# Fused cross-attention and product-key expert FFN: the start of the pipeline reordered around the loading and splitting of the expert matrices

## Chip, core and metric

One core of a Trainium2 chip. The metric is the device time of one execution, in microseconds (us). The kernel is one program for 16 batches; nothing is measured but its whole time.

## What is computed

Inputs: x and a context, each 16 batches of 256 tokens of 256 features (f32). Cut to what matters:

```
h   = x + softmax(causal(layernorm(x) Wq (ctx Wk)^T / 16)) (ctx Wv)
n   = layernorm(h);  z = rmsnorm(n) * norm_w
for each of 8 heads: two queries from z (ffn_w_q), each against 64 keys
    top 8 of each half, top 8 of the 64 sums  ->  expert number i1*64 + i2, score fs
wd, wu = expert_down[number], expert_up[number]      (4096 experts, 256 features)
out = h + sum over 64 picks of gelu(z . wd) * relu(fs) * wu
```

The kernel doesn't gather the picked experts. It multiplies z with all 4096 rows of expert_down, applies GELU, multiplies with a mostly empty weight matrix S (experts by tokens, built from the picks by one-hot products), and multiplies the result with expert_up.

## The kernel before, in words

**Tiling.** 128 partitions; a batch is two token tiles of 128. The 4096 experts are 32 tiles of 128. To keep precision with f16 products, each of expert_down (turned, `down_t`), expert_up (`up`), the keys (`keys_q`), z (`z16`) and the weighted hidden values (`w_hi`, `w_lo`) is stored as a high f16 part and a low f16 remainder. Keys and query weights are multiplied together once into a matrix of 1024 columns, so the similarities (`sims`) are z times that matrix.

**Passes and slots.** Each engine runs the same loop: passes `it` = 0 to 18, each with 16 slots `k`. Pass `it` holds the front of batch `it` (attention, normalising, sims, search of the top 8), the picks of batch `it`-1, the dense part (products with all experts) of batch `it`-2, and the output of batch `it`-3. The order on each engine is that of the program text; semaphores alone tie the engines. The dense part begins with pass 2. Passes 0 and 1 have none, and between passes 0 and 1 stands the stage `experts`.

**The front on VectorE.** Before pass 0 it takes the moments of the first x and normalises it. In a pass: slot 2 takes the largest scores (L851, L853); slot 6 adds attention to x (L868), takes the moments of the next batch's x (`x_moments`, L677, which waits for its load) and of h (L650, L654); slot 7 takes the inverse roots by Newton steps and normalises h (L565); slot 9 makes the low part of z (L891); slot 10 normalises the next x; slots 12 to 15 search (`search`, L702 the indices, L704 the values). The picks stand in slots 0 to 4 (`best_sums` L714 and L720, `best_numbers` L728, `find_keys`, `encode`), the one-hot groups in slots 7 to 14 (`one_hot`: hot_a L796, hot_j L800, hot_b L805), the product with S in each slot (`times_weight`, L819). Helper `ts` is L565, whatever it computes. TensorE does the front's turns and products in slots 0 to 5 (L1057, q L1076, scores L1083 and L1085, v L1091, L1097, attention L1103), z's turn in slot 8, the sims in slots 10 to 13 (L1119); ScalarE copies each out of PSUM (`copy`, L416).

**Loads (SP, one queue).** In this order: attention wq and wk, x of batch 0, ctx of batch 0, wv, two halves of the keys, ffn_wq (2 MB), norm_w as a column (`norm_col`, L329) and as a row on every partition (`norm_row`), expert_down and expert_up. The last two are four transfers of 2 MB (L315), each to 64 partitions in rows of 1 KB:

```
for w, src, semaphore in ((down_in, expert_down, down_loaded), (up_in, expert_up, up_loaded)):
    for a in range(2):
        weight(w[a * NKEY : (a + 1) * NKEY],
               src.rearrange("(i j2 jp) d -> jp i j2 d", j2=NE, jp=2)[a], semaphore)
```

Only then comes the loop over passes: `load_ctx(it+1)` (L345), which waits for slot 3 of TensorE's front, and `load_x(it+1)` (L340), which waits for x1 of the batch before; ahead of both the store of batch `it`-3 (L350).

**Setup of the expert matrices.** `down_in` and `up_in` share the memory of S (`s_all`).
- Norm: GpSimd multiplies `down_in` by `norm_row` in four chunks of eight tiles (L390), when both halves of expert_down are there, and takes the largest key over the partitions (L388) ahead of the fourth.
- Scales: VectorE, slot 6 of pass 0, `keys()` (L576): largest key (L579), largest of the first half of `up_in` (L617), the key's scale, largest of the first down chunk by expert (L597), low part of the keys (L590). Slot 8, `down_scales()`: the other three chunks and the experts' scales (power of two). Slot 12, `up_largest(1)`. ScalarE makes the keys' high part in slot 5 (L523), after it evicts the keys (L520).
- Split of expert_down, the stage `experts(0)` after pass 0: ScalarE scales each tile (L548, 32 times), TensorE turns groups of 4 tiles, one half of the features each, through all 8 PSUM banks (L972), ScalarE writes the high part (L554, 16 times), VectorE the low part (L644, 16 times). VectorE computes the common scales first (all_max, s_scale, out_scale); TensorE waits for the whole before pass 1.
- Split of expert_up: GpSimd scales all of it (L399), then in pass 1, slots 5 to 12, ScalarE makes the high part in eight pieces (L538) and GpSimd the low part (L404). TensorE waits for it before pass 2.

Expert number i1*64 + i2 lies on partition i1 + 64*(i2 mod 2), tile i2 // 2; `encode` (L766) computes that pair for the one-hot vectors.

## Time and profile before

| | us |
|---|---|
| median of 3 runs (lowest, highest) | 1248.16 (1247.35, 1249.68) |
| profiled execution, its time | 1250.31 |
| its span, first to last instruction | 1248.5 |
| mean granted TensorE clock in it | 0.952 of full |

Busy in the span: TensorE 1114.5 us (89%), its weight loads 923.8 (74%), VectorE 1055.5 (85%), ScalarE 839.6 (67%), GpSimd 57.5 (5%). A busy share says nothing of which engine is waited for; the timeline of an engine does, which lists its instructions by start, with the idle time ahead of one in brackets and what ended it. A time that is the difference of two starts holds the issue gaps as well, and overlapping starts of successive instructions, so it is the one to add up.

### The profile page before, as it was taken

What the parts mean: (1) busy time and instruction counts of PE and PEld (TensorE: products, weight loads), DVE (VectorE), ACT (ScalarE), POOL (GpSimd) and SP (SyncE); (2) the same over time, 40 slices, a digit from 0 to 9 for tenths busy, and PEclk for the clock granted to TensorE, in tenths of its full rate; (3) what the DMA queues carried; (4) which work ended last, traced back from release to release, by engine and by line L of the source; (5) the groups of instructions that cost most, each with busy time, mean ns of one, the idle gap of its engine ahead of it and who ended that gap; (6) DMA issues with size and microseconds to landing.
All of it is one profiled execution on the core that took longest, in us unless ns stands there. A gap on an engine that the chain in (4) does not pass through costs nothing.

```text
span 1248.5 us, 30557 instructions
## 1 busy us (share of the span) xinstructions
PE 1114.5 (89%) x11848; PEld 923.8 (74%) x11848; DVE 1055.5 (85%) x3863; ACT 839.6 (67%) x1664; POOL 57.5 (5%) x33
## 2 busy tenths in 40 slices
PE   7006449999999999999999999999999999998998
PEld 5004337888888888888888888888888888887887
DVE  1099898989989898989898998989898989899732
ACT  2007257777777777777777777777777777776775
POOL 1424240000000000000000000000000000000000
PEclk9557679999999999999999999999999999999999
DMA  9900000000000000000000000000000000000000
GB/s 232 184 0 1 17 1 18 2 27 2 27 2 1 27 2 27 2 27 2 27 2 27 2 27 2 2 27 2 27 2 27 2 27 2 11 1 11 2 10 9
DMA packets 25808, 26.46 MB, mean 21 GB/s; under 512 B 1216, under 2 KB 25664, under 8 KB 25664
## 3 DMA queue, kind: packets, MB, share of 16 engines
q1 hardware_dynamic: 25664, 24.52, 8.1%
q8 instruction: 93, 1.52, 0.5%
q14 instruction: 51, 0.42, 0.1%
HBM read 20.32 MB, written 4.19 MB: 20 GB/s over the span
## 4 chain that ended last, share of the span: by engine, by line
PE 64%; DVE 18%; ACT 8%; issue 5%; SPq 4%; DMA 1%; ACTq 0%; DVEq 0%
PE bank L1006 21%; PE bank L988 12%; PE bank L1038 9%; PE bank L990 6%; PE bank L1119 6%; PE bank L1012 3%; DVE hot_a L796 3%; SPq L315 3%; DVE hot_b L805 2%; PE bank L1076 2%; PE bank L1103 2%; ACT bank L439 2%; ACT L504 1%; PE bank L1083 1%; PE bank L1057 1%
## 5 line engine op out<-in xcount | busy, mean ns | idle before, releaser
L1006 PE MATMUL bank<-z,down_t 128*128 128x256 f16 x3072 | 379.5, 274 | 8.5 <-ACT w_lo L429 8.5
L988 PE MATMUL bank<-up,w_hi 128*128 128x256 f16 x2048 | 349.7, 273 | 1.9 <-DVEq L839 1.9
L1006 PEld LDWEIGHTS bank<-z,down_t 128*128 128x128 f16 x3072 | 292.6, 98 | 65.9 <-ACT w_lo L429 20.4
L439 ACT ACTIVATE bank<-bank,gelu_scale 128x256 f32<-128x256 f32 x512 | 207.7, 444 | 175.6 <-PE bank L1006 173.2
L990 PE MATMUL bank<-up,w_lo 128*128 128x256 f16 x1024 | 279.5, 273 | 0.0
L819 DVE TENSOR_TENSOR bank<-bank,s_all 128x512 f32<-128x512 f32 x256 | 177.5, 693 | 88.5 <-ACT bank L439 83.2
L988 PEld LDWEIGHTS bank<-up,w_hi 128*128 128x128 f16 x2048 | 199.6, 98 | 49.8 <-issue 2.1
L481 ACT ACTIVATE s_all<-bank,s_scale 128x512 f32<-128x512 f32 x256 | 161.9, 684 | 81.8 <-PE bank L1038 80.8
L422 ACT ACTIVATE w_hi<-bank 128x512 f16<-128x512 f32 x256 | 154.9, 605 | 32.1 <-DVE bank L819 31.6
L1038 PE MATMUL bank<-hot_b,hot_a 128*128 128x64 f16 x4096 | 143.7, 195 | 29.4 <-DVE hot_b L805 25.4
L1038 PEld LDWEIGHTS bank<-hot_b,hot_a 128*128 128x128 f16 x4096 | 138.4, 99 | 39.0 <-DVE hot_b L805 33.5
L805 DVE TENSOR_TENSOR hot_b<-hot_j,weights_t 128x2048 f16<-128x2048 f16 x128 | 158.6, 1239 | 4.4
L796 DVE TENSOR_TENSOR hot_a<-codes_t,col 128x2048 f16<-128x2048 f16 x128 | 157.2, 1228 | 2.2 <-PE bank L1038 2.1
L429 ACT ACTIVATE w_lo<-bank 128x512 f16<-128x512 f32 x256 | 153.0, 598 | 1.0 <-PE bank L1012 1.0
L990 PEld LDWEIGHTS bank<-up,w_lo 128*128 128x128 f16 x1024 | 100.2, 98 | 11.8
L1119 PE MATMUL bank<-keys_q,z 128*128 128x512 f16 x384 | 96.1, 389 | 7.4 <-DVE z L891 7.4
L1012 PE MATMUL bank<-w_hi,minus 128*128 128x512 f16 x256 | 97.3, 380 | 4.0 <-ACT w_hi L422 3.3
L702 DVE FIND_INDEX8 top_at<-top,sims 128x8 uint16<-128x64 f32 x512 | 100.1, 219 | 0.0
L704 DVE MAX8 top<-sims 128x8 f32<-128x64 f32 x512 | 67.8, 210 | 0.7 <-ACT sims L416 0.4
L1057 PE MATMUL bank<-ident,normed 128*128 128x128 f32 x128 | 20.7, 286 | 53.4 <-DVE normed L565 53.4
L1119 PEld LDWEIGHTS bank<-keys_q,z 128*128 128x128 f16 x384 | 34.1, 100 | 40.8 <-issue 11.4
L800 DVE TENSOR_TENSOR hot_j<-codes_t,col 128x512 f16<-128x512 f16 x128 | 57.4, 449 | 0.0
(125 smaller groups left out, 1087.3 us busy)
## 6 DMA issues: line engine op xcount, KB each, us to landing
x_in<-in_x SPq DMA_DIRECT2D x16, 256.0 KB, 3.2
q_t<-in_ctx SPq DMA_DIRECT2D x16, 256.0 KB, 3.1
s_all<-in_L_ffn_expert_down SPq DMA_DIRECT2D x2, 2048.0 KB, 23.3
s_all<-in_L_ffn_expert_up SPq DMA_DIRECT2D x2, 2048.0 KB, 32.4
out_dram<-x SPq DMA_DIRECT2D x16, 256.0 KB, 2.2
up<-in_L_ffn_w_q SPq DMA_DIRECT2D x1, 2048.0 KB, 10.5
up<-in_L_ffn_keys SPq DMA_DIRECT2D x2, 256.0 KB, 5.9
up<-in_L_xattn_w_q SPq DMA_DIRECT2D x1, 256.0 KB, 2.9
```

Source lines behind the costliest of these rows:

```text
L422: nc.scalar.activation(w_hi[:, n % WBUF].rearrange("p e t -> p (e t)"), h_ps[n % HBUF][:], ACT.Copy).then_inc(w_hi_ready, 1)
L429: nc.scalar.activation(w_lo[:, n % WBUF].rearrange("p e t -> p (e t)"), h_ps[n % HBUF][:], ACT.Copy).then_inc(w_lo_ready, 1)
L439: g = nc.scalar.activation(tile, tile, ACT.Gelu, scale=gelu_scale[:, 2 * k + e : 2 * k + e + 1])
L481: s = nc.scalar.activation(tiles[:, :, :, at : at + HG], s_ps[half][:].rearrange("p (n t j) -> p t j n", t=NT, n=HG), ACT.Copy, scale=s_sc ...
L796: hot.add(nc.vector.tensor_tensor(hot_a[:, g % 2].rearrange("p t (c e) -> p t c e", e=2), every(0, P), pairs(col[:]).unsqueeze(1).to_broad ...
L805: nc.vector.tensor_tensor(hot_b[:, g % 2].rearrange("p t q (z c) -> p t (q z) c", z=NT), hot_j[:].unsqueeze(2).to_broadcast(runs), weights ...
L819: nc.vector.tensor_tensor(tile, tile, s_all[:, of % 2, 2 * j : 2 * j + 2, :].rearrange("p e t -> p (e t)"), ALU.mult).then_inc(w_ready, 1)
L988: mm(acc[t], w_hi[:, (n - UP_LAG) % WBUF, e, cols], up[:, 2 * j + e, part, :], start=(j == 0 and e == 0 and t == 0 and part == 0), stop=Fa ...
L990: u = mm(acc[t], w_lo[:, (n - UP_LAG) % WBUF, e, cols], up[:, 2 * j + e, 0, :], start=False, stop=last, skip_group_check=True)
L1006: h = mm(h_ps[n % HBUF][:, e * NTOK : (e + 1) * NTOK], down_t[:, gp, a, j * P : (j + 1) * P], z16[:, (it + 1) % 3, zp, a, :], start=(e == ...
L1038: m = mm(o, hot_a[:, g % 2, i, :], hot_b[:, g % 2, i, part, :], start=(part == 0), stop=(part == 1))
L1119: m = mm(f_ps[c][:, :], z16[:, b % 3, zp, a, t * P : (t + 1) * P], keys_q[:, kp, a, c * BANK : (c + 1) * BANK], start=(j == 0), stop=(j == ...
```

## The change

- SP loads x of batch 1 directly behind ctx of batch 0, and in pass `it` loads x of batch `it`+2. x has one semaphore for even and one for odd batches.
- Both expert matrices come in four pieces each of 1 MB (eight tiles), on all 128 partitions, in rows of 8 KB; each has its own semaphore. Expert e now lies on partition e // 32, tile e mod 32, and `encode` computes that pair, in as many instructions as before.
- GpSimd's multiplications and subtractions go. norm_w is applied when a turned group is evicted, where the features are partitions: `norm_scale` is norm_col times the inverse of twice a power of two from the largest of norm_w (`norm_scales`, six steps and a reduction), and that power enters gelu_scale and the largest of down.
- The stage `experts` of pass 0 goes. Scaling, turning (`turn_down`) and both evictions (`high_down`, `low_down`) of the eight groups are put into slots: on ScalarE scaling in slots 10 and 13 of pass 0, high parts from slot 13 of pass 0 to slot 2 of pass 1; on TensorE groups 0 to 5 in slot 13 of pass 0, groups 6 and 7 in slots 0 and 1 of pass 1; on VectorE by LOW_DOWN. Six PSUM banks are used instead of eight, so group q waits for `low_down(q-3)`.
- `keys()` moves behind the normalising of h (slot 7); the largest of expert_up is taken in four pieces, two there and two in slot 9.
- expert_up: scale joined to the high part on ScalarE (slots 3, 4, 6, 7 of pass 1), low part on VectorE by LOW_UP.

```diff
+    UP_AT = {3: (0, 1), 4: (2, 3), 6: (4, 5), 7: (6, 7)}
+    TURNED = 6
+    LOW_DOWN = {(0, 13): 0, (0, 14): 1, (0, 15): 2, (1, 0): 3, (1, 1): 4, (1, 2): 5, (1, 3): 6, (1, 4): 7}
+    LOW_UP = {5: (0, 1, 2, 3), 8: (4, 5), 9: (6, 7)}
...
             sp.dma_start(ctx_in[:], ctx[0].rearrange("(t p) d -> p t d", p=P)).then_inc(ctx_loaded, 16)
+            load_x(1)
             weight(wv[:], halves(attn_wv), wv_loaded)
...
+            for w, src, semaphores in ((down_in, expert_down, down_loaded), (up_in, expert_up, up_loaded)):
+                for i in range(NCHUNK):
+                    weight(w[:, chunk(i)], src.rearrange("(p j) d -> p j d", j=NE)[:, chunk(i)], semaphores[i])
...
                     load_ctx(it + 1)
-                    load_x(it + 1)
+                    if it + 2 < NBATCH:
+                        load_x(it + 2)
...
-                nc.gpsimd.tensor_tensor(down_in[:, tiles], down_in[:, tiles],
-                                        norm_row.unsqueeze(1).to_broadcast([P, NE // NCHUNK, D]),
-                                        ALU.mult).then_inc(down_normed, 1)
...
-            nc.gpsimd.tensor_tensor(up_in, up_in, up_scale.unsqueeze(1).to_broadcast([P, NE, D]),
-                                    ALU.mult).then_inc(up_scaled, 1)
...
-                nc.gpsimd.tensor_tensor(up[:, tiles, 1, :], up_in[:, tiles], up[:, tiles, 0, :],
-                                        ALU.subtract).then_inc(up_lo_ready, 1)
...
+                        if it == 0 and k == 10:
+                            for q in range(2):
+                                scale_down(q)
                         if 10 <= k < 14:
...
                             copy(sims[:, i // 2, (i % 2) * BANK : (i % 2 + 1) * BANK], f_ps[i % 2][:])
+                            if it == 0 and i == 0:
+                                scale_down(2)
+                            if it == 0 and i == 3:
+                                for q in range(6):
+                                    high_down(q)
+                                    scale_down(q + 3)
+                    if it == 1 and k in (1, 2):
+                        high_down(k + 5)
...
+            def high_down(q):
+
+                for a in range(ND):
+                    g = q * ND + a
+                    act.wait_ge(down_turned, g + 1)
+                    nc.scalar.activation(down_t[:, 0, a, q * BANK : (q + 1) * BANK], down_bank(g)[:], ACT.Copy,
+                                         scale=norm_scale[:, a : a + 1]).then_inc(down_hi_ready, 1)
...
+            def low_up(i):
+
+                tiles = slice(i * NE // NG, (i + 1) * NE // NG)
+                dve.wait_ge(up_hi_ready, i + 1)
+                nc.vector.scalar_tensor_tensor(up[:, tiles, 1, :], up_in[:, tiles], up_scale, up[:, tiles, 0, :],
+                                               ALU.mult, ALU.subtract).then_inc(up_lo_ready, 1)
...
             def keys():
 
+                down_largest(0)
                 dve.wait_ge(keys_raw_ready, 2 * ND)
...
-                up_largest(0)
+                down_largest(1)
+                down_largest(2)
                 dve.wait_ge(key_max_shared, 1)
...
-                down_largest(0)
+                down_largest(3)
+                down_scales()
                 dve.wait_ge(keys_hi_ready, 1)
...
+                up_largest(0)
+                up_largest(1)
...
+            def low_down(q):
+
+                for a in range(ND):
+                    g = q * ND + a
                     cols = slice(q * BANK, (q + 1) * BANK)
                     dve.wait_ge(down_hi_ready, g + 1)
-                    nc.vector.tensor_tensor(down_t[:, 1, a, cols], bank[g % 8][:], down_t[:, 0, a, cols],
-                                            ALU.subtract).then_inc(down_lo_ready, 1)
+                    nc.vector.scalar_tensor_tensor(down_t[:, 1, a, cols], down_bank(g)[:], norm_scale[:, a : a + 1],
+                                                   down_t[:, 0, a, cols], ALU.mult,
+                                                   ALU.subtract).then_inc(down_lo_ready, 1)
...
-                        if isinstance(it, int) and it == 0 and k == 6:
+                        if it == 0 and k == 7:
+                            norm_scales()
                             keys()
...
+                        if it == 0 and k == 9:
+                            up_largest(2)
+                            up_largest(3)
...
+                    if (it, k) in LOW_DOWN:
+                        low_down(LOW_DOWN[it, k])
+                    if it == 0 and k == 15:
+                        expert_scales()
+                    if it == 1 and k in LOW_UP:
+                        for i in LOW_UP[k]:
+                            low_up(i)
...
+            def turn_down(q):
+
+                if q == 0:
+                    pe.wait_ge(keys_raw_ready, 2 * ND)
+                for a in range(ND):
+                    g = q * ND + a
+                    pe.wait_ge(down_scaled, 4 * (q + 1))
+                    after(pe, down_lo_ready, g - TURNED + 1)
+                    for i in range(4):
+                        t = turn(down_bank(g)[:, i * P : (i + 1) * P], down_in[:, 4 * q + i, a * P : (a + 1) * P], ident[:])
+                    t.then_inc(down_turned, 1)
...
+                    if b == 0 and i == 3:
+                        for q in range(6):
+                            turn_down(q)
+                if b == 1 and k < 2:
+                    turn_down(6 + k)
```

## Rows read from the trace of the kernel before

**Rows 1.** The page's head.
```profile
span 1248.5 us, 30557 instructions
```

**Rows 2.** Windows: stretch, length, busy time (instructions) by engine, granted clock, DMA share, GB/s.
```profile
5.00:14.00 9.00, 6.66 (x24) 4.76 (x23) 3.69 (x18) 2.56 (x5) 0.00 (x0) 1.00 1.04 335
15.00:60.00 45.00, 14.63 (x105) 13.15 (x103) 1.66 (x5) 6.00 (x13) 13.39 (x3) 0.69 1.11 194
205.00:1240.00 1035.00, 1020.32 (x11158) 852.71 (x11156) 917.06 (x3392) 764.68 (x1524) 0.00 (x0) 1.00 0.04 12
```

**Rows 3.** Timeline of SP: start, length, engine, line, operation, out<-in, count.
```profile
51.27 1.35 SPq L340 DMA_DIRECT2D x_in<-in_x  x1
```

**Rows 4.** Timeline of VectorE, passes 0 and before; in brackets idle time before and its releaser.
```profile
24.59 0.88 DVE L868 SCALAR_TENSOR_TENSOR x<-bank,inv_sum,x_in 128x256 f32<-128x256 f32 x2 [4.10 <-PE bank L1103]
...
63.23 0.75 DVE L650 BATCH_NORM_STATS2 stats<-x_in 128x6 f32<-128x256 f32 x2 [37.77 <-DMA x_in<-in_x]
...
65.58 2.25 DVE L579 TENSOR_REDUCE w_lo<-sims 128x1 f32<-128x2048 f32 x1
...
75.14 2.34 DVE L590 SCALAR_TENSOR_TENSOR keys_q<-sims,w_lo,keys_q 128x2048 f16<-128x2048 f32 x1
...
84.80 6.67 DVE L597 TENSOR_REDUCE w_lo<-s_all 128x8 f32<-128x2048 f32 x3
...
98.92 2.12 DVE L704 MAX8 top<-sims 128x8 f32<-128x64 f32 x16 [0.41 <-ACT sims L416]
...
112.23 7.27 DVE L644 TENSOR_TENSOR down_t<-bank,down_t 128x512 f16<-128x512 f32 x12
```

**Rows 5.** Timeline of VectorE, pass 2, without GpSimd beside it.
```profile
192.32 1.23 DVE L714 TENSOR_TENSOR hot_a<-top 128x1024 f32<-128x1024 f32 x1
...
215.85 0.23 DVE L565 TENSOR_SCALAR var<-mean_var 128x2 f32<-128x2 f32 x2
...
218.94 1.22 DVE L796 TENSOR_TENSOR hot_a<-codes_t,col 128x2048 f16<-128x2048 f16 x1
```

**Rows 6.** Timeline of VectorE, pass 1.
```profile
122.93 3.16 DVE L714 TENSOR_TENSOR hot_a<-top 128x1024 f32<-128x1024 f32 x1
...
142.04 0.88 DVE L868 SCALAR_TENSOR_TENSOR x<-bank,inv_sum,x_in 128x256 f32<-128x256 f32 x2 [3.16 <-PE bank L1103]
...
145.30 1.16 DVE L565 TENSOR_SCALAR var<-mean_var 128x2 f32<-128x2 f32 x2
...
151.13 1.22 DVE L796 TENSOR_TENSOR hot_a<-codes_t,col 128x2048 f16<-128x2048 f16 x1
...
159.32 0.68 DVE L891 SCALAR_TENSOR_TENSOR z<-bank,z 128x512 f16<-128x512 f32 x1
159.92 2.55 DVE L796 TENSOR_TENSOR hot_a<-codes_t,col 128x2048 f16<-128x2048 f16 x1
...
167.72 0.73 DVE L565 TENSOR_SCALAR normed<-x_in,mean_var,rstd 128x256 f32<-128x256 f32 x2
...
177.10 2.34 DVE L800 TENSOR_TENSOR hot_j<-codes_t,col 128x512 f16<-128x512 f16 x1
```

**Rows 7.** Timeline of TensorE: first sims, turned group, q and the step after the scores.
```profile
93.49 7.24 PE L1119 MATMUL bank<-keys_q,z 128*128 128x512 f16 x24 [7.43 <-DVE z L891]
...
107.15 1.97 PE L972 MATMUL bank<-ident,s_all 128*128 128x128 f32 x8 [0.59 <-ACT s_all L548]
...
124.89 3.56 PE L1076 MATMUL bank<-normed_t,wqk 128*128 128x256 f32 x8 [0.74 <-ACT normed_t L416]
...
130.71 1.95 PE L1091 MATMUL bank<-wv,ctx_t 128*128 128x256 f32 x8
```

**Rows 8.** Timeline of ScalarE: scaling of four tiles of down_in.
```profile
105.40 1.70 ACT L548 ACTIVATE s_all<-s_all,w_lo 128x256 f32<-128x256 f32 x4
```

**Rows 9.** DMA issues of the page: KB each, us from issue to landing.
```profile
up<-in_L_xattn_w_q SPq DMA_DIRECT2D x1, 256.0 KB, 2.9
```

**Rows 10.** SP's waits: who waited for whom, us in total, times, longest.
```profile
SPq L350 <- DVEq L839: 1027.1, 16, 69.8
```

More of the change, by code:

```diff
@@ L531, in body @@
                     if lagged(stages, k, 1) and k < S_AT[0]:
                         high_part(n - 1)
-                    if isinstance(it, int) and it == 1 and UP_AT <= k < UP_AT + NG:
-                        i = k - UP_AT
-                        tiles = slice(i * NE // NG, (i + 1) * NE // NG)
-                        act.wait_ge(up_scaled, 1)
-                        nc.scalar.activation(up[:, tiles, 0, :], up_in[:, tiles], ACT.Copy).then_inc(up_hi_ready, 1)
-            def experts(it):
-                if it != 0:
+                    if it == 1 and k in UP_AT:
+                        for i in UP_AT[k]:
+                            tiles = slice(i * NE // NG, (i + 1) * NE // NG)
+                            act.wait_ge(scales_ready, 1)
+                            nc.scalar.activation(up[:, tiles, 0, :], up_in[:, tiles], ACT.Copy,
+                                                 scale=up_scale).then_inc(up_hi_ready, 1)
@@ L557, in _ @@
-            passes(act, body, experts)
+                for j in range(4 * q, 4 * q + 4):
+                    nc.scalar.activation(down_in[:, j, :], down_in[:, j, :], ACT.Copy,
+                                         scale=row_max[:, j : j + 1]).then_inc(down_scaled, 1)
+            def high_down(q):
[4 more added lines that the diff above has]
+                                         scale=norm_scale[:, a : a + 1]).then_inc(down_hi_ready, 1)
@@ L560, in _ @@
+            passes(act, body)
         @block.vector
@@ L591, in keys, with norm_scales @@
                                                ALU.subtract).then_inc(keys_q_ready, 1)
+                up_largest(0)
+                up_largest(1)
             def down_largest(i):
[L595 to L597 removed]
+                dve.wait_ge(down_loaded[i], 16)
+                st.add(nc.vector.tensor_reduce(row_max[:, chunk(i)], down_in[:, chunk(i)], X, ALU.max,
                                                apply_absolute_value=True))
+            def norm_scales():
+                dve.wait_ge(norm_loaded, 16)
+                dve.wait_ge(keys_loaded, 16 * 4)
+                st.link(nc.vector.tensor_reduce(norm_exp, norm_row, X, ALU.max, apply_absolute_value=True))
+                st.link(ts(norm_exp, norm_exp, 1e-30, None, ALU.max))
+                power_of_two(norm_exp, norm_exp, st)
+                st.link(ts(norm_exp, norm_exp, 2.0, None, ALU.mult))
+                inverse(norm_scale[:, 0:1], norm_exp, st)
+                st.link(ts(norm_scale, norm_col, norm_scale[:, 0:1], None, ALU.mult))
             def down_scales():
[L602 to L603 removed]
                 st.met()
@@ L611, in down_scales, with up_largest, expert_scales @@
                 dve.sem_inc(row_scale_ready, 1)
-            def up_largest(half):
-                dve.wait_ge(up_loaded, 16 * 2)
-                tiles = slice(half * NE // 2, (half + 1) * NE // 2)
-                st.add(nc.vector.tensor_reduce(up_halves[:, half : half + 1], flat(up_in[:, tiles]), X, ALU.max,
+            def up_largest(i):
+                dve.wait_ge(up_loaded[i], 16)
+                st.add(nc.vector.tensor_reduce(up_parts[:, i : i + 1], flat(up_in[:, chunk(i)]), X, ALU.max,
                                                apply_absolute_value=True))
-                if half == 1:
+                if i == NCHUNK - 1:
                     st.met()
-                    st.link(nc.vector.tensor_reduce(up_max[:, 1:2], up_halves, X, ALU.max))
+                    st.link(nc.vector.tensor_reduce(up_max[:, 1:2], up_parts, X, ALU.max))
                     dve.sem_inc(experts_max_ready, 1)
-            def experts(it):
-                if it != 0:
-                    return
+            def expert_scales():
                 dve.wait_ge(experts_max_shared, 1)
@@ L893, in body @@
                                 ALU.subtract).then_inc(z_lo_ready, 1)
-                        if isinstance(it, int) and it == 0 and k == 8:
-                            down_scales()
                     if "following" in stages and k == 10:
@@ L915, in _ @@
             x_normalise(0)
-            passes(dve, body, experts)
+            passes(dve, body)
         @block.tensor
```

91 lines of the change are left out of this document (29 added, 62 removed).

## The prediction

> **What bounds the kernel now.** I read the page's head first, for the span [rows 1], and then the stretches by window [rows 2]. From 205 to 1240 us TensorE is busy 1020 of 1035 us at the full granted clock, and nothing in the diff changes an instruction count there: the picks are only numbered another way. So the change can move time in the first 192 us alone, before VectorE begins pass 2 at 192.32. In that stretch the transfers come next: 335 GB/s from 5 to 14 us (tiles on all partitions), 194 GB/s from 15 to 60 us, when the four 2 MB halves of the expert matrices land on 64 partitions each [rows 2]. SP issues the load of the second x at 51.27 only, behind all of them [rows 3]. VectorE's own timeline shows the price: it finishes x1 of batch 0 at 24.59 + 0.88 = 25.5 us, and then sits idle for 37.77 us until the second x lands, at 63.23, since it takes the moments of batch 1's x in the same slot [rows 4]. Everything else in the start waits behind VectorE. From 63.23 to 122.93, where it begins pass 1, VectorE needs 59.7 us, and pass 1 lasts from 122.93 to 192.32, 69.4 us [rows 4 to 6].
>
> **The change part by part.**
>
> **1. Load of x one batch earlier.** SP issues the second x as its fifth transfer, so it lands before 25 us and the wait of 37.8 us is gone. Its 256 KB take 0.8 us at 335 GB/s; wv, the keys and the expert matrices come that much later. What could be late next at that place is the first expert piece, see 3.
>
> **2. VectorE in pass 0, from 25.5 us.** I add up its program in the new order, each term as a difference of start times:
> - both pairs of moments 2.35 (63.23 to 65.58) [rows 4]; root and normalising of batch 0: 3.1, from pass 2 (215.85 to 218.94), where GpSimd is silent [rows 5]. These are 14 small steps of 0.2 us and two of 0.3;
> - norm_scales is new: one reduction over 256 columns (an eighth of the 2.25 us row, 0.3) and six small steps, 1.55 [rows 4, 5];
> - largest key 2.2; four reductions of down_in, 6.67/3 = 2.22 each, 8.9; key scale in four small steps 0.8; down_scales, one reduction and seven small steps 1.55; low part of the keys 2.3 [rows 4];
> - the largest of up_in in four pieces of 2048 columns, each of the form of the 2.25 us row, with the joint 9.1; low part of z 0.6 (159.32 to 159.92) [rows 6]; normalising the second x 0.65;
> - search of both token tiles and expert_scales together 13.3 (98.92 to 112.23); three low_down calls, which stand between the search halves, of two evictions each at 7.27/12 = 0.61, 3.65 [rows 4]. A factor for each partition is added to them; low z has the same form with a constant, and takes the same.
>
> Sum 50.0, so VectorE reaches pass 1 at 75.5. One short wait comes on top: the search can start 98.92 - 93.49 = 5.4 us after z's low part ([rows 4, 7]), that is at 53.2 + 5.4, and ScalarE puts a scale_down between two copies of sims; I take 0.3. Pass 1 begins at **75.8** instead of 122.93, **47.1 us** earlier. Of this 37.8 is the removed wait; the rest is ScalarE's scaling and evicting (the old stage between the passes, now beside the searches) and GpSimd's interference.
>
> **3. What has to hide under it.** The loads: from about 15.8 us, 8.39 MB at 335 GB/s is 3.13 us a piece, so the pieces land from 19 to 41 us. VectorE asks for the four down pieces at 32.5, 36.9, 39.1 and 42.1 us and for the up pieces at 48.2, 50.4, 53.2 and 55.4: no wait. At the 194 GB/s of [rows 2] they would land every 5.4 us, the last at 59.0, and only the last two are late: up_largest(3) would start at 59.0 instead of 55.4, which costs about 3.4 us. I take 335, since the pieces now span all partitions like the tiles of 5 to 14 us. The Trainium skill, SBUF — State Buffer, "Door 1: The DMA port swizzle", gives the reason: partitions 0 to 63 reach only half of the 16 ports; the two rates of [rows 2] agree with it. ScalarE: row_scale_ready is there at 45.9; a group costs 4 scalings, 1.70, and two evictions [rows 8], about 2.6 us. From the last sims copy at 61 it evicts group q at about 61 + 2.6(q + 1), so groups 0, 1 and 2 are done by 69, before VectorE asks at 64.5, 68.1 and 72.6. The keys' wait on ScalarE (43 to 44.3) ends before VectorE's own work does. TensorE may turn group 5 when low_down(2) has emptied banks, at 73.8 us; it is done at 75, within VectorE's time. GpSimd keeps two cross-partition maxima only; the first lies under two reductions of down_in, the second under the search.
>
> **4. Pass 1.** From its 69.4 us I take what GpSimd's tensor operations and one wait cost VectorE. Best sums take 3.16 us for 1.23 in pass 2: 1.9. The stretch from 145.30 to 151.13 is 5.8 for 3.1: 2.7. A one-hot group takes 8.19/3 = 2.73 (151.13 to 159.32); that of 159.92 to 167.72 takes 7.8: 5.1. The 2.34 us hot_j at 177.10 is 1.9 over its peers. The wait of 3.16 before 142.04 is covered, since VectorE gets more to do before that place. Together 14.8 [rows 5, 6].
>
> Added on VectorE: five low_down calls, 6.1, and eight low_up of 1024 columns. No row has this shape; the nearest is the keys' low part, same operation and types on 2048 columns, 2.34 with 2.26 between starts, so 1.14 each and **9.1** together [rows 4]. From below, half that if it ran as fast per element as the f16 operations (1.2 us for 2048 [rows 6]): 4.6; from above 9.6 by the row's own duration. I take 9.1. ScalarE's share (up high, two high_down) falls where it waits for TensorE.
>
> A new wait: TensorE turns group 6 at k = 0 and group 7 at k = 1, behind low_down(3) and (4) on VectorE, and ahead of q and the scores on its own queue. low_down(3) begins at 75.8 + 3.5 and frees banks at 79.9 and 80.5; a group of eight transposes lasts 1.97 [rows 7], so q starts at 81.9. Then q 2.0 to 3.6 us, group 7 not before low_down(4) at 85.3 and until 86.3 to 87.5, scores 2 to 3 us (q, its copy and the scores together are 5.8, 124.89 to 130.71 [rows 7]). VectorE asks for the scores at 86.5 and gets them between 88.3 and 90.5: a wait of 1.8 to 4.0, taken as **2.9**.
>
> Pass 1: 69.4 - 14.8 + 6.1 + 9.1 + 2.9 = **72.7 us**, 3.3 more than now. Pass 2 begins at 75.8 + 72.7 = 148.5 instead of 192.3. **Gain 43.8 us**.
>
> The profiled execution took 1250.31 us with a span of 1248.5; the span becomes 1204.7. The median of the runs shown, 1248.16, lies 2.15 below the profiled execution; from it I get **1204.4 us**.
>
> **The rivals.**
> - *The loads bind instead.* VectorE would show waits on up pieces. If the rate stays at 194 GB/s: 1204.4 + 3.4 = 1207.8. For it: the expert load has never run faster here; against: 335 GB/s on tiles of full height. Another form: each piece pays for itself before the next moves. A 256 KB load takes 2.9 us to land where its bytes need 0.8, so 2.1 fixed [rows 9]; eight pieces at 3.13 + 2.1 end at 15.8 + 41.8 = 57.6, 2.2 us late: 1206.5. Against it: 335 GB/s was reached with transfers of 256 KB and 2 MB in one queue. The Trainium skill, DMA: Bandwidth & Descriptors, "Bandwidth", advises at least 1 MiB for each transfer and gives 6.15 us for 1 MB, which speaks against cutting 2 MB transfers in two. As an estimate from that page, eight in a row would take 49.2 us, the last piece would be 9.6 us late and the time 1214. Chance of both forms 0.12.
> - *TensorE's turned groups hold up pass 1.* If the granted clock stays at half and each turn, q and scores take the longer value, and the same delay reaches the probabilities and x1, the wait is 6 to 10 us instead of 2.9: 1208 to 1212. For it: TensorE idles from 33 to 53 us in the new order, and in the stretch around its idle time now the mean granted clock is 0.69, between 1.2 and 2.4 GHz [rows 2]. Against: 9 us of VectorE work lies between scores and x1. Chance 0.13.
> - *More is gained*: no new wait and cheap low_up, 1204.4 - 2.9 - 4.5 = 1197. Chance 0.05.
> - *The second x still lands late*, behind something in the queue: pass 0 starts at 63.23 and only 59.7 - 50.3 = 9.4 us less 3.3 is left, 1242. Against: it is issued right behind the first ctx. Chance 0.01.
> - *Slower*: in every pass SP now waits for x1 of the current batch before it goes to the store and the ctx load of the next pass. If that made the store or ctx late, the price is paid in some 15 passes; from 43.8/15 = 2.9 us a pass the gain is gone, and at 5 us it is 1204 + 75 = 1279. Against: x1 is ready a third into a pass, the next store at slot 3 of the next one, and SP spends 1027 us waiting for just that [rows 10]. Chance 0.02.
>
> **How the numbers follow.** Forecast 0.67, within 1200 to 1208. A measurement here tells apart about 0.2%, 2.5 us. Range: down to the full gain case; up to TensorE's long wait, 1212, with the pieces 2 us late as well: 1197 to 1214. The only cases that are not faster are the SP one (0.02) and a sum of mishaps that cancels (0.01): faster 0.97, same 0.01, slower 0.02.
>
> **What would show it.** Right: the moments of the second x at 25.5 us without a wait; about 335 GB/s from 16 to 41 us; GpSimd silent but for two maxima; best sums of pass 1 at 75.8 and of pass 2 near 148; low_up at 1.1 to 1.2 us; a wait of some 3 us before the maximum of scores in pass 1; the distance from pass 2 to the end unchanged, 1056 us. Wrong: VectorE waiting on a load between 32 and 60 us; ScalarE late with high parts; passes 2 to 15 longer than now.

## The result, and the profile after

The changed kernel takes 1215.4 us (median of 4 runs, 1211.9 to 1218.2), against 1247.8 before: ratio 0.973, interval 0.972 to 0.974. It is faster, as forecast, but by 32 us where 43.8 were forecast; 1215.4 lies outside the range of 1197 to 1214. Its profiled execution took 1211.85 us, span 1210.0.

VectorE's timeline, against [rows 4 to 6]:

```profile
32.81 0.88 DVE L895 SCALAR_TENSOR_TENSOR x<-bank,inv_sum,x_in 128x256 f32<-128x256 f32 x2 [4.09 <-PE bank L1137]
33.60 0.74 DVE L677 BATCH_NORM_STATS2 stats<-x_in 128x6 f32<-128x256 f32 x2
...
56.19 4.47 DVE L643 TENSOR_REDUCE w_lo<-s_all 128x1 f32<-128x2048 f32 x2
60.58 0.68 DVE L919 SCALAR_TENSOR_TENSOR z<-bank,z 128x512 f16<-128x512 f32 x1
61.18 4.47 DVE L643 TENSOR_REDUCE w_lo<-s_all 128x1 f32<-128x2048 f32 x2
...
83.89 1.23 DVE L741 TENSOR_TENSOR hot_a<-top 128x1024 f32<-128x1024 f32 x1
...
95.96 0.29 DVE L878 TENSOR_REDUCE neg_max<-bank 128x1 f32<-128x128 f32 x1 [1.15 <-PE bank L1119]
...
105.21 4.86 DVE L586 SCALAR_TENSOR_TENSOR up<-s_all,w_lo,up 128x1024 f16<-128x1024 f32 x4
...
155.39 1.22 DVE L741 TENSOR_TENSOR hot_a<-top 128x1024 f32<-128x1024 f32 x1
```

The mechanism is there: no wait between x1 (32.81) and the moments of the second x (33.60), two pieces of up_in in a row at 56.19 and at 61.18 without a wait, pass 1 at 83.89 and pass 2 at 155.39. But x1 itself stands at 32.81, not at 24.59 as in [rows 4]. From x1 to pass 1 it is 51.1 us, forecast 51.2; pass 1 is 71.5, forecast 72.7; from pass 2 to the end 1054.6, before 1056.2. What differs is the start: everything is 8.2 us late from TensorE's first instruction on. TensorE's timeline begins with these rows, first of the kernel before, then of the changed one; both wait for a constant of GpSimd:

```profile
4.84 1.94 PE L928 MATMUL bank<-ident,up 128*128 128x128 f32 x8 [4.84 <-POOL newton L382]
13.07 1.94 PE L962 MATMUL bank<-ident,up 128*128 128x128 f32 x8 [13.07 <-POOL newton L395]
```

GpSimd's own timeline, of the same execution:

```profile
1.42 0.96 POOL L383 MEMSET weights_t<- 128x1024 f16 x1
10.91 0.24 POOL L384 IOTA col<- 128x128 f16 x1 [8.53 <-issue]
...
12.82 0.10 POOL L395 MEMSET newton<- 128x4 f32 x1
45.24 0.38 POOL L398 PARTITION_ALL_REDUCE w_lo<-w_lo  x1 [32.31 <-DVE w_lo L593]
66.00 0.44 POOL L400 PARTITION_ALL_REDUCE w_lo<-w_lo  x1 [20.38 <-DVEq L648]
```

TensorE now waits until 13.07 for the last constant of GpSimd (newton). GpSimd sat idle for 8.53 us ahead of its first iota, released by nothing that the profile shows ("issue"). The trace's rows for that line alone (durations in ns, then first and last start) have one thing more, a pair of pool configurations, 2.4 us from the start:

```profile
L384 POOLq MODIFY_POOL_CONFIG  x2: 12/12/12, 2.4 to 2.4; - x2
L384 POOL IOTA col<- x1: 236/236/236, 10.9 to 10.9; 128x128 f16 x1
```

The kernel before has the same pair at 2.6 us, so the pair alone doesn't tell of a gap. Its GpSimd timeline has the iota at once, and the same kind of gap elsewhere, at the first tensor operation behind a cross-partition maximum:

```profile
2.67 0.25 POOL L371 IOTA col<- 128x128 f16 x1 [0.29 <-issue]
...
67.97 0.38 POOL L388 PARTITION_ALL_REDUCE w_lo<-w_lo  x1 [13.78 <-DVE w_lo L579]
75.44 6.39 POOL L390 TENSOR_TENSOR s_all<-s_all,w_hi 128x2048 f32<-128x2048 f32 x1 [7.08 <-issue]
```

The loads run faster than forecast. Two windows of the changed kernel, columns as in [rows 2], the last of them the GB/s:

```profile
15.00:25.00 10.00, 6.88 (x25) 4.81 (x24) 1.97 (x10) 3.25 (x6) 0.00 (x0) 1.00 1.02 407
25.00:35.00 10.00, 8.60 (x58) 7.75 (x59) 2.69 (x10) 3.09 (x9) 0.00 (x0) 1.00 1.02 424
```

### The profile page after: what moved, and what is told of

The parts are those of the page before. It is cut to its first block, busy times and chain, and to the rows that moved or that the text cites. A ratio compares the mean times of both kernels' runs of the same rounds, so it can differ in the third digit from the quotient of the medians.

```text
span 1210.0 us, 30564 instructions
## 1 busy us (share of the span) xinstructions
PE 1109.4 (92%) x11848; PEld 921.5 (76%) x11848; DVE 1050.9 (87%) x3880; ACT 842.8 (70%) x1664; POOL 4.5 (0%) x20
## 4 chain that ended last, share of the span: by engine, by line
PE 66%; DVE 20%; ACT 7%; issue 6%; POOL 0%; DVEq 0%; ACTq 0%; POOLq 0%
PE bank L1040 21%; PE bank L1022 12%; PE bank L1072 9%; PE bank L1024 6%; PE bank L1153 6%; PE bank L1046 3%; DVE hot_a L823 3%; DVE hot_b L832 2%; PE bank L1110 2%; PE bank L1117 2%; PE bank L1137 2%; DVE top_at L729 2%; ACT bank L434 2%; PE bank L1091 1%; ACT L499 1%
## 5 line engine op out<-in xcount | busy, mean ns | idle before, releaser
L1153 PEld LDWEIGHTS bank<-keys_q,z 128*128 128x128 f16 x384 | 34.2, 100 | 54.7 <-issue 25.5
L827 DVE TENSOR_TENSOR hot_j<-codes_t,col 128x512 f16<-128x512 f16 x128 | 53.4, 417 | 0.0
L755 DVE FIND_INDEX8 hot_j<-best,hot_a 128x8 uint16<-128x64 f32 x256 | 50.1, 221 | 0.0
## 6 DMA issues: line engine op xcount, KB each, us to landing
s_all<-in_L_ffn_expert_down SPq DMA_DIRECT2D x4, 1024.0 KB, 12.1
```

The source lines that it names most:

```text
L1153: m = mm(f_ps[c][:, :], z16[:, b % 3, zp, a, t * P : (t + 1) * P], keys_q[:, kp, a, c * BANK : (c + 1) * BANK], start=(j == 0), stop=(j == ...
```

## The experiments

The kernel before ended with a tensor operation, the changed one ends with a maximum. The ratios below are to the kernel before, run beside each; its medians were 1248.9 to 1250.1.

**a_again**: the changed kernel unchanged.

> The changed kernel once more. Rival D (loads): the gap comes from the traffic of the loads at the start and varies, so another execution shows another gap, and the executions above 1215 are those with a longer one.

1217.4 us (1213.4 to 1218.6), ratio 0.975 (0.973 to 0.976). The gap is 8.59 us, where it was 8.53; that speaks against rival D, and the next run, with the same loads and no gap, refutes it. The executions above 1215 stay unexplained by it: only the profiled one was as low as 1213.4, and no trace of the changed kernel is of one above 1215.

**a_iota_last**: the changed kernel with one small iota as GpSimd's last instruction. Since most later runs build on this kernel, it is called `F` from here on.

```diff
             nc.gpsimd.partition_all_reduce(all_max, up_max, P, rmax).then_inc(experts_max_shared, 1)
+            nc.gpsimd.iota(spare_iota[:], [[1, K]], base=0, channel_multiplier=0,
+                           allow_small_or_imprecise_dtypes=True)
```

> The changed kernel with one iota of 8 columns on GpSimd behind its last cross-partition maximum; nothing waits for it. 
1205.3 us (1203.7 to 1208.5), ratio 0.9645 (0.963 to 0.966), 12 us less than a_again. GpSimd's timeline:

```profile
2.67 0.24 POOL L385 IOTA col<- 128x128 f16 x1 [0.28 <-issue]
...
62.51 0.44 POOL L401 PARTITION_ALL_REDUCE w_lo<-w_lo  x1 [20.38 <-DVEq L651]
69.81 0.14 POOL L402 IOTA spare_iota<- 128x8 f16 x1 [6.86 <-issue]
```

The first iota has no gap now; the added one has it, 6.86 us at 62.9 us, where nobody waits. Theory L holds for the start; the fall was 12 us, though, and not 8.2. The names of libraries are an inference: what the traces show is the gap, which operations it stands between, and that the last operation of a program decides on it.

**b_reduce_last**: the kernel before, with a maximum as GpSimd's last instruction.

```diff
+            nc.gpsimd.partition_all_reduce(spare_max[:], spare_in[:], P, rmax)
```

> The kernel before with one cross-partition maximum of a spare column as GpSimd's last instruction. Theory L: now this kernel has the gap of about 8.5 us ahead of its first iota and TensorE starts near 13 us, but its time stays at 1248 within 1 us, since VectorE waits for the second x until 63 us in any case: the wait covered a late start. Rival D: no gap. Rival C (the wait covers nothing, a late start costs what it lasts): 1256.

1249.1 us, ratio 0.9995 (0.9986 to 1.0004): no difference. GpSimd's timeline of this run:

```profile
11.47 0.24 POOL L374 IOTA col<- 128x128 f16 x1 [9.06 <-issue]
```

And VectorE's:

```profile
33.36 0.88 DVE L872 SCALAR_TENSOR_TENSOR x<-bank,inv_sum,x_in 128x256 f32<-128x256 f32 x2 [4.09 <-PE bank L1107]
62.03 0.75 DVE L654 BATCH_NORM_STATS2 stats<-x_in 128x6 f32<-128x256 f32 x2 [27.80 <-DMA x_in<-in_x]
```

The gap is there, 9.06 us, x1 is as late as in the changed kernel (33.36), and VectorE's wait for the second x has shrunk from 37.77 to 27.80. The wait which the change removes had been the cover of everything ahead of it. Rival C (a late start costs what it lasts) fails here.

**b_early_x**: of the whole change only the early load of x, with its two semaphores.

```diff
+            sp.dma_start(x_in[:, 1], x[1].rearrange("(t p) d -> p t d", p=P)).then_inc(x_loaded[1], 16)
             weight(wv[:], halves(attn_wv), wv_loaded)
...
-                    load_x(it + 1)
+                    if it + 2 < NBATCH:
+                        load_x(it + 2)
```

> The kernel before with the early load of x alone, all else as it was. My reading: VectorE goes on at 25.5 us and makes both moments, but the next instruction but one is the largest of the first half of up_in, which waits for both halves of expert_up, near 62 us; so only the moments (2.4 us) and the largest key (2.2 us) get out of the way and the time falls by 5 to 6 us to 1242. Rival: the wait for x is what counts by itself, 37.8 us less: 1210.

1242.0 us, ratio 0.994 (0.992 to 0.995): the expected time, 8 us less than the 1250.1 beside it, where a fall of 5 to 6 was expected. VectorE's timeline:

```profile
24.60 0.88 DVE L870 SCALAR_TENSOR_TENSOR x<-bank,inv_sum,x_in 128x256 f32<-128x256 f32 x2 [4.09 <-PE bank L1105]
25.39 0.74 DVE L652 BATCH_NORM_STATS2 stats<-x_in 128x6 f32<-128x256 f32 x2
...
34.06 2.29 DVE L581 TENSOR_REDUCE w_lo<-sims 128x1 f32<-128x2048 f32 x1 [6.24 <-ACT sims L522]
62.39 4.42 DVE L619 TENSOR_REDUCE w_lo<-s_all 128x1 f32<-128x4096 f32 x1 [26.05 <-DMA s_all<-in_L_ffn_expert_up]
```

As read: the moments come at 25.39, and the wait is back two steps on, 26.05 us for the second expert matrix. Most of the gain needs the new order and the pieces as well; f_late_x below shows that they in turn need the early x.

**f_half**: `F` with each piece in two transfers of 64 partitions.

```diff
+                    for a in range(2):
+                        weight(w[a * NKEY : (a + 1) * NKEY, chunk(i)],
+                               src.rearrange("(p j) d -> p j d", j=NE)[a * NKEY : (a + 1) * NKEY, chunk(i)],
+                               semaphores[i])
```

> The kernel of a_iota_last with each piece of the expert matrices loaded as two transfers to 64 partitions each, same layout. Theory P (partitions): the rate falls from 410 GB/s to about 194, the pieces come every 5.4 us, the last at about 59, when VectorE has asked for it since 55: VectorE waits 3 to 4 us on the last pieces and the time is 1208.7. Rival (row length sets the rate: 1 KB rows before, 8 KB now): the rate stays above 335 and the time at 1205.3.

1208.6 us (1208.3 to 1208.6), ratio 0.9675 (0.966 to 0.969). The time is the expected one, the reason is not. Three windows of this run, columns as in [rows 2]:

```profile
15.00:25.00 10.00, 9.00 (x25) 6.81 (x26) 0.79 (x3) 1.77 (x6) 0.00 (x0) 1.00 1.04 235
25.00:35.00 10.00, 8.77 (x72) 8.28 (x71) 4.65 (x22) 2.06 (x4) 0.00 (x0) 1.00 1.01 228
35.00:45.00 10.00, 1.95 (x18) 1.71 (x17) 9.72 (x14) 2.42 (x4) 0.38 (x1) 0.81 1.02 230
```

VectorE's timeline, where it asks for the pieces of up_in:

```profile
52.93 4.47 DVE L649 TENSOR_REDUCE w_lo<-s_all 128x1 f32<-128x2048 f32 x2
57.32 0.68 DVE L925 SCALAR_TENSOR_TENSOR z<-bank,z 128x512 f16<-128x512 f32 x1
57.91 4.47 DVE L649 TENSOR_REDUCE w_lo<-s_all 128x1 f32<-128x2048 f32 x2
```

The rate is 228 to 235 GB/s against 407 to 424, so the number of partitions sets most of it, as theory P has it. The pieces still arrive in time: the loads end before 55 us, and the reductions stand in pairs without a wait, the last of them at about 60. With an x1 at 24.6 VectorE would have asked for the last piece at 55.4, still behind the end of the loads at 54.5. The 3 us are a late x1 (29.54 in this profile), see below; all four executions were at 1208.3 to 1208.6.

**f_late_x**: `F` with `load_x(1)` moved behind the expert matrices in SP's program.

```diff
-            load_x(1)
...
+            load_x(1)
```

> The kernel of a_iota_last with the second x loaded behind the experts again. The pieces end near 37 us, so x lands at 38 to 40; VectorE is ready for it at 25.5 us and waits 13 to 14 us; nothing catches that up, since VectorE has no other wait before pass 1 longer than 1.2 us: 1218.5. Rival: only the order on the queue matters little now that the experts load in half the time, and the time rises by less than 3 us.

1218.4 us (1216.3 to 1219.8), ratio 0.976 (0.974 to 0.977), 13 us above `F`. In the profile x landed at 37.68, a wait of 7.55 us for VectorE, and x1 stood at 29.26. The profiled execution of `F` had x1 at 29.30, so the two compare: 1217.62 against 1208.46, 9.2 us, of which 7.55 is the wait and 1.6 the stretch from pass 2 to the end (1056.3 against 1054.7), on which more below. By the medians the early load is worth 13 us: for an execution whose x1 is not late, the wait for the second x would be longer by as much. The next paragraph tells where x1 loses its time.

**The other 4 us.** In `F`'s profile x1 stood at 29.30 and not at 24.6. TensorE's timeline shows where, here from a further run of `F` (f_again):

```profile
4.81 1.94 PE L965 MATMUL bank<-ident,up 128*128 128x128 f32 x8 [4.81 <-POOL newton L396]
7.93 3.78 PE L971 MATMUL bank<-up 128*128 128x256 f32 x8 [1.18 <-ACT up L410]
...
13.30 1.06 PE L1094 MATMUL bank<-ident,normed 128*128 128x128 f32 x4
15.05 3.78 PE L1113 MATMUL bank<-normed_t,wqk 128*128 128x256 f32 x8 [0.69 <-ACT normed_t L414]
19.52 1.22 PE L1120 MATMUL bank<-ctx_t,q_t 128*128 128x128 f32 x4 [0.69 <-ACT q_t L414]
```

The same stretch of TensorE's timeline in the changed kernel's profile:

```profile
21.15 0.60 PE L1091 MATMUL bank<-ident,normed 128*128 128x128 f32 x4
22.49 1.99 PE L1110 MATMUL bank<-normed_t,wqk 128*128 128x256 f32 x8 [0.74 <-ACT normed_t L411]
25.17 0.71 PE L1117 MATMUL bank<-ctx_t,q_t 128*128 128x128 f32 x4 [0.69 <-ACT q_t L411]
```

The same products of batch 0's front take 1.06, 3.78 and 1.22 us in `F` and 0.60, 1.99 and 0.71 in the changed kernel: about half the rate, and the three groups alone are 2.8 us longer. With the rest of the front it makes 4.3 us up to x1 (28.90 here, 4.7 in the profile of a_iota_last). The half rate doesn't begin there: the first two groups, of eight products each, take 1.94 and 3.78 us in both kernels, and 1.04 and 1.99 in a_warm2 below, where TensorE was at work just before. So TensorE begins at half rate in every trace without products ahead; in some executions that ends with the second group, in others it lasts to about 24.6 us. The granted clock recorded for the start is 1.00 in all of these. Only f_best's trace has a lower record there, 0.77 for 10 to 15 us and 0.89 for 15 to 20, and its q products took 3.68 us at 12.67: that fits a clock at the lower of its two levels (1.2 and 2.4 GHz), which the other traces don't record. Theories W and W2: the half rate comes of TensorE's idle start.

**f_warm** and **a_warm**: nine products ahead of TensorE's first in `F`, 26 in the changed kernel.

```diff
+            pe.wait_ge(warm_ready, 1)
+            for _ in range(9):
+                mm(bank[7][:], warm[:, 0:P], warm, start=True, stop=True)
             pe.wait_ge(attn_loaded, 16 * 2)
```

> The kernel of a_iota_last with nine products of a zeroed f16 tile, 512 columns each, on TensorE ahead of its first real product, in the 4.8 us in which it waits for the constants. Theory W: a part of the executions runs the front of batch 0 at half rate after an idle start (in the profile of a_iota_last the steps from 12 to 24 us took twice the time, 3.5 us in all); work ahead of it keeps the rate, so the spread shrinks and the median falls by up to 2 us, to 1203.5. Rival: the half rate has nothing to do with what TensorE did before; time and spread stay, 1205.3.

> The changed kernel with 26 such products, which fill TensorE's first 11 to 12 us (some 6 us if it runs at full rate). The changed kernel had 1217.4 us against 1205.3 with the iota at the end: 12.1 us, where the late start explains 8.2. Theory W: the other 4 us are the half rate of the front after an idle start of 13 us, so this kernel takes about 1213.4. Rival: the 4 us have another cause (GpSimd, loads) and the time stays at 1217.

f_warm: 1204.9 us (1204.0 to 1205.1), ratio 0.964 (0.963 to 0.966): the median is that of `F` within the noise, the spread is 1.2 us instead of 4.7. Theory W has the spread right and not the median (1203.5). Its profile has the whole front at full rate and x1 at 22.38, 2.2 us ahead of [rows 4]. a_warm: 1217.4 us (1213.9 to 1218.6), not the 1213.4 of theory W. Its 26 products ended at 9.1 us and left 3.8 us idle.

**a_warm2**: 46 products, in the changed kernel.

> The changed kernel with 46 products of 512 zero columns ahead of TensorE's first real one, so that it is busy up to about 13 us (the 26 of a_warm ended at 9.1 and left 3.8 us idle). Theory W2: 1213.4, since the front of batch 0 runs at full rate in every execution. Rival: the time stays at 1217.4.

1210.5 us (1210.0 to 1213.0), ratio 0.970 (0.9685 to 0.971), 6.9 us less than a_again (6.0 by the ratios), with a first real product that is even 0.5 us later:

```profile
1.17 12.52 PE L962 MATMUL bank<-hot_b 128*128 128x512 f16 x46 [1.17 <-DVE hot_b L945]
13.53 1.04 PE L968 MATMUL bank<-ident,up 128*128 128x128 f32 x8
15.74 1.99 PE L974 MATMUL bank<-up 128*128 128x256 f32 x8 [1.18 <-ACT up L409]
```

The first two groups of real products also take half of what they took (1.04 for 1.94, 1.99 for 3.78). x1 is at 30.58, 2.2 us earlier than in the changed kernel's profile, by these two groups. So W2 holds in direction: what TensorE did right before sets the rate at which the front begins. The first two groups give 2.2 of the 6 to 7 us; the other 4 or so fit a front at half rate in most executions of the changed kernel, which is argued and not traced, as its two profiles and that of a_warm are all of executions at 1214 or below.

**f_delay**: `F` with memsets ahead of GpSimd's first iota.

```diff
+            st.add(nc.gpsimd.memset(hot_a[:].rearrange("p a b c -> p (a b c)"), 0.0))
+            st.add(nc.gpsimd.memset(hot_b[:].rearrange("p a b c d -> p (a b c d)"), 0.0))
+            st.add(nc.gpsimd.memset(hot_j[:].rearrange("p a b -> p (a b)"), 0.0))
```

> The kernel of a_iota_last with some 8 us of memsets on GpSimd ahead of its first iota: the same late start as in the changed kernel, with the right library. If a late start is all that the library costs, this kernel's time is that of the changed kernel, 1217, though its profile shows 8 us. If it is 1213.3, the library itself takes 4 us longer in executions without a profile than in those with one. Theory W2: the 4 us are TensorE's half rate in the front of batch 0 after an idle start of 13 us; then 1217 here as well.

1215.0 us, ratio 0.9715 (0.970 to 0.973); two groups, 1210.9 (twice) and 1215.0 to 1215.3 (three times). TensorE started at 12.18, 7.3 us later than in `F`; `F` has 1203.5 to 1205.7 (six times) and 1207.9 to 1208.5 (four times). Each group is about 7 us up: a late start costs what it lasts, and the library nothing beyond its gap. 1213.3 came in no execution. The profiled execution, 1215.29, has the front at half rate and x1 at 36.35. Whether a late start makes the half rate more frequent is open: three of five here, four of ten in `F`, seven of nine above 1215 in the changed kernel.

**f_turn_later**: `F` with groups 6 and 7 turned in slots 2 and 3 of pass 1.

```diff
-                if b == 1 and k < 2:
-                    turn_down(6 + k)
+                if b == 1 and k in (2, 3):
+                    turn_down(4 + k)
...
-                    if it == 1 and k in (1, 2):
-                        high_down(k + 5)
+                    if it == 1 and k in (2, 3):
+                        high_down(k + 4)
```

> The kernel of a_iota_last with groups 6 and 7 turned behind the scores and behind v (slots 2 and 3 of pass 1) instead of ahead of q and of the scores. My reading of the wait before the largest score (1.1 us): it goes, and nothing else waits, so 1.1 us less, 1204.2. Rival: ScalarE's high parts come too late for VectorE in slots 3 and 4, and the time is the same or up to 2 us more.

1206.9 us (1202.7 to 1209.5), ratio 0.965 (0.964 to 0.967): by the median unclear, as both groups of executions are in it. By the profile clear: the wait before the largest score is gone and pass 1 takes 70.4 us (79.96 to 150.37) instead of 71.5.

**f_pool_low**: the changed kernel with expert_up's scaling and low part on GpSimd again, ScalarE's parts in slots 5 to 12.

```diff
+            nc.gpsimd.tensor_tensor(up_in, up_in, up_scale.unsqueeze(1).to_broadcast([P, NE, D]),
+                                    ALU.mult).then_inc(up_scaled, 1)
...
+                nc.gpsimd.tensor_tensor(up[:, tiles, 1, :], up_in[:, tiles], up[:, tiles, 0, :],
+                                        ALU.subtract).then_inc(up_lo_ready, 1)
```

> The changed kernel with expert_up's scaling and low part on GpSimd again, in the slots of the kernel before; GpSimd's last instruction is then a tensor operation, so the start is not late. VectorE is rid of 9.7 us in pass 1 and gets GpSimd's interference back. In the kernel before that was 11.7 us for the same operations. Expected: the two nearly cancel, pass 1 of 71.5 + 2 = 73.5 us, time 1207. Rival (interference is small where VectorE's own operations are the longer ones): 1198.

1220.0 us (1219.8 to 1224.9), ratio 0.979 (0.977 to 0.981). Pass 1 takes 86.3 us. Both expectations fail. Pass 1 is 12.8 us over the expected 73.5, and one row holds 10.7 of that (12.6 us too long here, 1.9 in the kernel before), in VectorE's timeline of this run:

```profile
75.68 13.86 DVE L748 TENSOR_TENSOR hot_a<-top 128x1024 f32<-128x1024 f32 x1
```

GpSimd's timeline has this beside it:

```profile
74.61 13.84 POOL L402 TENSOR_TENSOR s_all<-s_all,w_lo 128x8192 f32<-128x8192 f32 x1 [16.39 <-DVEq L664]
```

The sum of two tiles in SBUF, 1.23 us elsewhere, lasts 13.86, until GpSimd's scaling of 13.84 us has ended. In the kernel before that scaling lay mostly beside evictions from PSUM, which kept their 0.61 us [rows 4], and only 1.9 us of it fell on VectorE. The Trainium skill, SBUF — State Buffer, "SBUF: two separate sides", calls the port pair of these two engines an exclusive lock held for a whole instruction; this row agrees.

**f_best** and **f_again**: iota, nine products and later turning together; and `F` once more.

> The iota at the end, the nine products ahead of TensorE's first, and groups 6 and 7 turned later, together. In profiles the later turning took 1.1 us from pass 1 (71.5 to 70.4), and the nine products gave 1204.9 with a spread of 1.2 us; together 1203.8, spread below 2 us. Rival: the 1.1 us are given back in the dense part, 1204.9.

> The kernel of a_iota_last once more. If the front at half rate is a matter of the single execution, the times again fall into two groups, near 1204 to 1205 and near 1208.5, as before (one of five at 1208.5), and the profile shows the half rate (second product of TensorE's front 1.06 instead of 0.60 us) just where the time is near 1208.5. Rival: the two groups are the dense part's, whose length in the profiles is 1054.6, 1056.2 or 1057.4 us; then the profile's front and its time don't go together.

f_best: 1202.9 us (1202.6 to 1204.3), ratio 0.963 (0.962 to 0.964), 46 us less than the kernel before and 12.5 less than the changed one. f_again: 1207.9 us; five executions at 1203.5, 1205.2, 1207.9, 1207.9 and 1208.2, the profiled one at 1207.9 with the front at half rate.

**The last 110 us.** The stretch from pass 2 on was 1054.6 us in that profile, 1055.9 in f_best's and 1057.5 in f_warm's. The difference lies in one place, the 20 us that begin 110 us before the end, and goes with the granted clock there. The changed kernel, a_again and f_warm, columns as in [rows 2]:

```profile
1100.00:1120.00 20.00, 16.64 (x143) 13.22 (x141) 17.08 (x78) 11.57 (x26) 0.00 (x0) 1.00 0.04 15
1101.60:1121.60 20.00, 16.65 (x130) 12.81 (x127) 15.64 (x75) 10.45 (x23) 0.00 (x0) 0.91 0.04 15
1093.30:1113.30 20.00, 16.65 (x119) 12.27 (x117) 14.39 (x65) 9.29 (x21) 0.00 (x0) 0.83 0.05 15
```

In all sixteen profiles a clock of 1.00 there goes with 1054.5 to 1054.7 us from pass 2 to the end, 0.91 with 1055.9 to 1056.4 (the kernel before among them), and 0.83 with 1057.3 to 1057.5. TensorE has a lull of about 4 us there, in which it is busy 1.0 to 1.3 us. In the changed kernel's profile the clock stays at its upper level through it. In a_again it is below for some 3.5 us behind the lull, and in f_warm at 0.50, the lower level, from 1101.3 to 1107.3 us. Which of these an execution gets is open. Both profiles of `F` near 1208 have the shortest stretch and the slow front, so what sets them above the fast group is the front; no execution of the fast group was traced. In the same way the changed kernel's profiled 1211.85, with the shortest stretch, could be 1214.8 by the clock near the end, but not the 1215.4 to 1218.6 of its slower executions.

## Why the prediction was wrong, step by step

- **The unread step is the start.** The sum began at x1 = 25.5 us, taken from [rows 4] as given, and part 3 said of GpSimd only that it "keeps two cross-partition maxima". Which library the last of them leaves, and who waits for GpSimd's first instructions, was not asked. The term was put at nothing and measured 8.2 us. The sign of it was in the trace of before: 7.08 us of "issue" ahead of the tensor operation at 75.44, behind the first maximum. The Trainium skill, GPSIMD Engine Reference, "Instruction dispatch", tells of an invisible load of approximately 6 us at the first call of a freshly loaded kernel behind a pool configuration; the gaps here are longer, 6.7 to 7.4 us at that step within an execution and 8.3 to 9.1 at its start.
- **The cover was not priced.** The forecast removed a wait of 37.8 us and asked what is late next, only among the loads. The same wait had also covered whatever made x1 late: b_reduce_last shows it for the library, and a half rate that lasts, 4.3 us, is shorter than the 27.8 us of wait that were left. In `F` and f_delay the half rate is traced; that it holds in most executions of the changed kernel fits a_warm2 and f_delay and was not traced.
- **The last term of the sum**, from the profiled execution to the median, failed too. The forecast put the median 2.15 us below the profile, as before; in the changed kernel it is 3.6 above (1215.4 against 1211.85). Of the difference of 5.7 us, 2.15 is that the kernel before had been profiled in the longest of its executions (1250.31, the others 1247.3 to 1249.7); the 3.6 fits the half rate, no longer covered.
- In sum: 1204.4 + 8.2 (start) - 0.1 (x1 to pass 1) - 1.2 (pass 1) - 1.6 (pass 2 to the end) + 5.7 (median) = 1215.4. The 1.6 is luck: the profile before had the clock of 0.91 near its end, the profile after 1.00.
- **Part 1** held: no wait at the second x. f_late_x prices the early load at 9 to 13 us in the new order, b_early_x at 8 in the old.
- **Part 2** held as a sum: 51.1 us from x1 to pass 1, forecast 51.2. A low_down eviction took 0.66 us instead of 0.61 between starts; other terms were a little shorter.
- **Part 3**: the pieces were in time. The rate is 407 to 424 GB/s instead of the 335 taken. Rows of 8 KB instead of 1 KB are the likely reason, but no run changed the row length alone. The rival of binding loads did not occur. Even on half the partitions, in f_half, the rate was 228 to 235 GB/s and not 194, and nobody waited. The rival of a fixed cost for each transfer fell too: at the measured rate the eight pieces take about 20 us together, where its two terms were 41.8 and 49.2.
- **Part 4**: pass 1 took 71.5 us, forecast 72.7. A low_up call took 4.78/4 = 1.2 us where 1.14 was forecast, five low_down calls 6.6 where 6.1 was. The new wait for the scores was 1.15 where 2.9 was forecast: q ended 9.0 us into the pass, as in the middle of the forecast's bounds, but the scores came 12.1 us into it instead of 13.6, after group 7 in 1.29 us. What is left, 69.4 + 6.6 + 9.6 + 1.15 - 71.5 = 15.2, is the interference and the old wait of 3.16, read as 14.8. Of TensorE's rival only the condition occurred: the granted clock was 0.50 from 80 to 85 us and 0.76 from 90 to 95, but 1.00 from 95 on, and the wait was short. What f_turn_later removed was 1.1 us.
- The rival of SP's queue did not occur: pass 2 lasts 65.8 us and each of the next ones 67.6, before and after.

## What to carry to other kernels

Before a long wait is taken away, list what else ended under it: start-up steps and slow modes ahead of it that were shorter than the wait were free until now. Read the first instructions of the program again whenever its last ones change on an engine that keeps loaded code from one execution to the next. And where a step moves from GpSimd to VectorE, set its length against what it cost as a GpSimd operation, which depends on which of VectorE's operations it stopped: 1.9 us in the kernel before, 12.6 in f_pool_low, for the same 13.84 us.

## What the runs showed of the hardware that was not expected

- GpSimd, behind a cross-partition maximum: a gap of 6.7 to 7.4 us ahead of the next iota or tensor operation within an execution, 8.3 to 9.1 at the start when the program ends with that maximum (after, a_again, a_warm, a_warm2, b_reduce_last), 0.3 when it ends with an iota or a tensor operation.
- TensorE begins at half rate, with a recorded granted clock of 1.00, unless it was at work just before. The half rate ended with the second group of products in some executions and lasted 20 us from TensorE's first product in others; why is open.
- The granted clock behind a lull near the end (a mean of 1.00, 0.91 or 0.83 over 20 us) goes with a difference of up to 3 us between executions of otherwise the same length.
- Loads: 194 GB/s (64 partitions a transfer, rows of 1 KB, 2 MB), 228 to 235 (64, 8 KB, 0.5 MB), 335 (128, most rows of 1 KB, 256 KB and 2 MB), 407 to 424 (128, 8 KB, 1 MB).
